# The first four index gathers of a recommendation tower hold one and a half steps each

**Profile.** One profiled execution on the slowest core, in us unless ns is written; L12 is line 12 of the kernel. 1 busy time (PEld: TensorE's weight loads), 2 busy tenths in 40 slices (PEclk: granted clock), 3 DMA queues, 4 the chain that ended last, 5 costly groups with the idle time before them and its releaser, 6 DMA issues.

```text
span 85.9 us, 3194 instructions; the slowest of 8 cores (81.6 to 85.9 us)
## 1 busy us (share of the span) xinstructions
PE 77.1 (90%) x1243; PEld 63.6 (74%) x1243; DVE 57.0 (66%) x91; ACT 37.6 (44%) x107; POOL 26.8 (31%) x30
## 2 busy tenths in 40 slices
PE   1995966996998999999999799999999999999961
PEld 1441546772897686889998599889999999989950
DVE  3735858936999969499977877898988606200030
ACT  4200802402787733566642488258465338030140
POOL 3187750674580383700746301820000000000000
PEclk9999999999999999999999999999999999999999
DMA  0960110011000000069620175116545000000000
GB/s 3 271 172 22 26 28 0 8 28 28 4 22 14 4 21 15 14 164 265 217 51 1 28 210 154 44 20 210 183 128 149 0 0 0 4 8 0 8 0 4
DMA packets 3042, 5.42 MB, mean 63 GB/s; under 512 B 934, under 2 KB 1472, under 8 KB 3028
## 3 DMA queue, kind: packets, MB, share of 16 engines
q1 hardware_dynamic: 2180, 4.13, 16.5%
q0 software_dynamic: 704, 0.64, 3.7%
q10 hardware_dynamic: 144, 0.46, 1.8%
HBM read 5.22 MB, written 0.00 MB: 61 GB/s over the span
## 4 chain that ended last, share of the span: by engine, by line
PE 68%; DVE 10%; issue 8%; DMA 5%; another core or an unknown queue 3%; POOL 2%; ACT 1%; DVEq 0%; ACTq 0%; POOLq 0%
PE banks L366 31%; PE banks L389 22%; DVE products L654 7%; PE banks L472 6%; PE banks L414 5%; DMA rows<-table,row_sb 3%; DMA ids_sb<-ids 2%; PE banks L334 2%; PE banks L456 2%; POOL rows L305 1%; PE banks L486 1%; DVE products L702 1%; DVE cyclic L697 1%; DVE products L704 1%
## 5 line engine op out<-in xcount | busy, mean ns | idle before, releaser
L366 PE MATMUL banks<-diagonal,products 128*64 128x80 f32 (+1 forms) x832 | 33.7, 236 | 2.6 <-issue 1.3
L366 PEld LDWEIGHTS banks<-diagonal,products 128*64 128x64 f32 (+1 forms) x832 | 29.6, 134 | 7.7 <-issue 6.8
L305 POOL DMA_INDIRECT rows<-table,row_sb x22 | 25.8, 1173 | 27.2 <-PE banks L366 16.8
L670 DVE TENSOR_TENSOR t_low<-banks,t_high 128x320 fp32r<-128x320 f32 x36 | 16.6, 487 | 9.2 <-ACT t_high L537 7.2
L537 ACT ACTIVATE t_high<-banks 128x320 fp32r<-128x320 f32 x36 | 15.3, 437 | 14.0 <-PE banks L366 12.4
L664 DVE TENSOR_TENSOR products<-cyclic 128x1638 f32<-128x1638 f32 x10 | 18.6, 1856 | 0.0
L389 PE MATMUL banks<-t_high,w_high 128*128 128x320 f32 (+1 forms) x42 | 13.8, 329 | 0.1
L389 PE MATMUL banks<-t_high,w_low 128*128 128x320 f32 (+1 forms) x42 | 12.9, 307 | 0.0
L389 PE MATMUL banks<-t_low,w_high 128*128 128x320 f32 x36 | 11.1, 307 | 0.0
L654 DVE TENSOR_TENSOR products<-cyclic 128x819 f32<-128x819 f32 x11 | 10.4, 1011 | 0.2
L414 PE MATMUL banks<-t_first,w_sum 128*128 128x320 f32 (+1 forms) x28 | 8.5, 442 | 0.7 <-issue 0.7
(11 more groups left out here) (55 smaller groups left out, 44.7 us busy)
## 6 DMA issues: line engine op xcount, KB each, us to landing
w_sb<-w SPq DMA_DIRECT2D x4, 448.0 KB
top_sb<-top SPq DMA_DIRECT2D x4, 256.0 KB, 2.8
w_part<-pairs_b ACTq DMA_DIRECT2D x1, 448.0 KB
w_part<-pairs_a SPq DMA_DIRECT2D x1, 448.0 KB
w_sb<-w SPq DMA_DIRECT2D x1, 384.0 KB
rows<-table,row_sb POOLq DMA_INDIRECT x22
w_sb<-w SPq DMA_DIRECT2D x1, 320.0 KB
top_dense<-top SPq DMA_DIRECT2D x1, 32.0 KB, 2.7
```

The source lines that it names most:

```text
L305: pool.indirect_dma_start(rows[0:n, m, DIM * q:DIM * (q + 1)], None, table, bass.IndirectOffsetOnAxis(ap=row_sb[0:n, 2 * m + q:2 * m + q + ...
L366: last = nc.tensor.matmul(t_bank[row:row + count, col:col + STEP_COLS], products[:, step % RING, pair:pair + count], diagonal[:, step, :], ...
L670: nc.vector.tensor_tensor(t_low[u % 2][:, c, :], t_bank_of(u, c)[:, 0:COLS], t_high[u % 2][:, c, :], ALU.subtract).then_inc(low_kept, 1)
```

**Timings so far.**

| what | before |
|---|---|
| time, median of 3 runs | 87.42 us (87.2 to 89.53) |
| time of the profiled execution | 87.49 us |
| its span, slowest core (core 5) | 85.9 us |
| spans of cores 0 to 3 / 4 to 7 | 81.6 to 82.3 / 83.5 to 85.9 us |
| busy: TensorE matmul / weight load | 77.1 / 63.6 us |
| busy: VectorE / ScalarE / GpSimd | 57.0 / 37.6 / 26.8 us |
| granted TensorE clock | 1.00 |

**Reference program.**

```python
def _cin_forward(x, Ws):
    x0 = x
    h = x
    outs = []
    for W in Ws:
        h = jnp.einsum('bid,bjd,ijh->bhd', x0, h, W)
        outs.append(h)
    out = jnp.concatenate(outs, axis=1)
    return out.sum(axis=-1)
...
e = jnp.stack([tbl_0[ids[:, 0]], tbl_1[ids[:, 1]], ...], axis=1)     # 512 x 39 x 64
z = _cin_forward(e, (L0_rec_W0, L0_rec_W1))
h = jnp.concatenate([z, dense_ctx], axis=1)
h = jnp.maximum(h @ W_top1 + b_top1, 0.0)
h = jnp.maximum(h @ W_top2 + b_top2, 0.0)
y = h @ W_top3
```

**Change tried.** The first six steps, formerly two sets of three steps with two gathers each, become four sets of one, two, one and two steps with one gather each. A gather still brings 117 rows: the first holds both halves of step 0 and the first half of step 1, the second the other half of step 1 and both halves of step 2. A set is turned by two small matmuls against parts of the identity, one for each half, so that the turn bank holds the first half of step 1 until the second gather has been turned beside it. Later sets are those of before with numbers higher by two. A turn now waits only until the cyclic form of the set in front of it is made, and ScalarE takes the diagonal form from the cyclic one instead of the turn bank. ScalarE makes both forms of the first four sets; of the fifth set VectorE makes the cyclic form. The gathers of the first nine steps are issued without a wait between them, as before.

The loads of W0 are split in two (chunks 0 to 2 and 3 to 6). VectorE adds the first part ahead of the products and the second part, with the sign of the last chunk, after step 3; ScalarE rounds W0 after the copies of the first quad. One copy of the first quad moves from VectorE to ScalarE, and the products of step 5 move behind VectorE's copies. TensorE has warm-up matmuls between the first turns.

```diff
+SETS = TRIOS + 2
...
-TURNS = {(1, 0): 3, (1, 3): 4, (2, 0): 5, (3, 0): 6, (3, 3): 7, (4, 3): 8, (5, 0): 9, (6, 0): 10}
+TURNS = {(1, 3): 6, (2, 0): 7, (3, 0): 8, (3, 3): 9, (4, 3): 10, (5, 0): 11, (6, 0): 12}
...
-FIRST_COPIES = ((5,), (0, 1))
-DVE_COPIES = (2, 3, 4)
-DVE_SPREADS = (1, 2)
+FIRST_COPIES = ((5,), (0, 1), (4,))
+DVE_COPIES = (2, 3)
+DVE_SPREADS = (4,)
+PACKED = 4
...
+W0_SPLIT = 3
+
+
+def first_of(m):
+
+    return (0, 1, 3, 4)[m] if m < PACKED else TRIO * (m - 2)
 
 
 def steps_of(m):
-    return min(TRIO, STEPS - TRIO * m)
+    return (1, 2, 1, 2)[m] if m < PACKED else min(TRIO, STEPS - first_of(m))
+
+
+def set_of(step):
+    return max(m for m in range(SETS) if first_of(m) <= step)
+
+
+def packed(q, m):
+
+    count = (2, 1)[q] if m % 2 == 0 else (1, 2)[q]
+    return slice(0, FEATURES * count) if q == 0 else slice(FEATURES * (TRIO - count), FEATURES * TRIO)
 
...
         def turned_rows(m):
-            return turn_bank[:, 0:steps_of(m) * FEATURES].rearrange("p (t f) -> p t f", f=FEATURES)
+
+            skipped = first_of(m) % TRIO if m < PACKED else 0
+            columns_of = slice(skipped * FEATURES, (skipped + steps_of(m)) * FEATURES)
+            return turn_bank[:, columns_of].rearrange("p (t f) -> p t f", f=FEATURES)
...
+        def cyclic_count(m):
+            return m + 1 - sum(d < m for d in DVE_SPREADS)
...
-            out = cyclic[:, :].rearrange("p (s f) -> p s f", f=CYCLE)[:, TRIO * m:TRIO * m + steps_of(m)]
+            out = cyclic[:, :].rearrange("p (s f) -> p s f", f=CYCLE)[:, first_of(m):first_of(m) + steps_of(m)]
...
-            sp.dma_start(w0_parts[0][:, :, :], pairs_a).then_inc(w0_loaded, 16)
+            sp.dma_start(w0_parts[0][:, 0:W0_SPLIT, :], pairs_a[:, 0:W0_SPLIT, :]).then_inc(w0_loaded[0], 16)
+            sp.dma_start(w0_parts[0][:, W0_SPLIT:, :], pairs_a[:, W0_SPLIT:, :]).then_inc(w0_loaded[1], 16)
...
-            for m in range(TRIOS):
+            for m in range(PACKED):
+                pool.indirect_dma_start(
+                    rows[:, m // 2, DIM * (m % 2):DIM * (m % 2 + 1)], None, table,
+                    bass.IndirectOffsetOnAxis(ap=row_sb[:, m:m + 1], axis=0),
+                ).then_inc(gathered[m], 16)
+            for m in range(2, TRIOS):
...
-                pe.wait_ge(gathered[m], 32)
-                if m >= 1 and m - 1 not in DVE_SPREADS:
-
-                    pe.wait_ge(diagonal_ready, m)
+                pe.wait_ge(gathered[m], 16 if m < PACKED else 32)
                 if m - 1 in DVE_SPREADS:
 
                     pe.wait_ge(early_cyclic, DVE_SPREADS.index(m - 1) + 1)
-                n = steps_of(m) * FEATURES
-                nc.tensor.transpose(turn_bank[:, 0:n], rows[0:n, m, :], ident[0:n, 0:n]).then_inc(turned, 1)
+                elif m >= 1:
+
+                    pe.wait_ge(cyclic_ready, cyclic_count(m - 1))
+                if m >= PACKED:
+                    n = steps_of(m) * FEATURES
+                    nc.tensor.transpose(turn_bank[:, 0:n], rows[0:n, m - 2, :], ident[0:n, 0:n]).then_inc(turned, 1)
+                    return
+                for q in range(2):
+
+                    cols = packed(q, m)
+                    count = cols.stop - cols.start
+                    to = 0 if m % 2 == 0 else FEATURES * (TRIO - count // FEATURES)
+                    last = nc.tensor.matmul(turn_bank[DIM * q:DIM * (q + 1), to:to + count],
+                                            rows[:, m // 2, DIM * (m % 2):DIM * (m % 2 + 1)],
+                                            ident[0:TRIO * FEATURES, cols], start=True, stop=True)
+                last.then_inc(turned, 1)
...
-                            pe.wait_ge(diagonal_ready, step // TRIO + 1)
+                            pe.wait_ge(diagonal_ready, set_of(step) + 1)
...
             turn(0)
-            warm_up(1)
             warm_up(1, 2)
+            turn(1)
+            warm_up(1, 2)
+            turn(2)
             take_t(0, range(WHOLE), (0,))
-            turn(1)
+            turn(3)
             take_t(0, range(WHOLE), (1, 2))
             take_t(0, FIRST_ORDER, (3,))
             take_t(0, (WHOLE,), range(QUAD))
-            turn(2)
             for c in range(CHUNKS):
                 take_first_g(0, c)
-            turn(TURNS[1, 0])
+                if c == 2:
+                    turn(4)
+            turn(5)
             take_t(1, range(*GROUPS[0]), range(QUAD))
             for c in range(*GROUPS[1]):
                 take_t(1, (c,), range(QUAD))
...
+            act.dma_start(w0_parts[1][:, 0:W0_SPLIT, :], pairs_b[:, 0:W0_SPLIT, :]).then_inc(w0_loaded[0], 16)
+            act.dma_start(w0_parts[1][:, W0_SPLIT:, :], pairs_b[:, W0_SPLIT:, :]).then_inc(w0_loaded[1], 16)
...
-                x = cyclic_parts(m)[1] if m in DVE_SPREADS else turned_rows(m)
-                steps = slice(TRIO * m, TRIO * m + steps_of(m))
+                x = cyclic_parts(m)[1]
+                steps = slice(first_of(m), first_of(m) + steps_of(m))
                 if m in DVE_SPREADS:
 
                     act.wait_ge(early_cyclic, DVE_SPREADS.index(m) + 1)
+                else:
+
+                    act.wait_ge(cyclic_ready, cyclic_count(m))
...
             spread(0)
-
-            act.wait_ge(w0_summed, 1)
-            act.activation(w0_high[:, :, :], w0_sum[:, :, :], ACT.Copy).then_inc(w0_high_ready, 1)
-            spread_diagonal(1)
+            spread(1)
+            spread(2)
+            spread(3)
...
-            spread_diagonal(2)
-            spread(TURNS[1, 0])
+            spread_diagonal(4)
+
+            act.wait_ge(w0_summed, 1)
+            act.activation(w0_high[:, :, :], w0_sum[:, :, :], ACT.Copy).then_inc(w0_high_ready, 1)
+            spread(5)
...
-            dve.wait_ge(w0_loaded, 32)
-            nc.vector.tensor_tensor(w0_sum[:, :, :], w0_parts[0][:, :, :], w0_parts[1][:, :, :], ALU.add).then_inc(w0_added, 1)
-
-            dve.wait_ge(w0_added, 1)
-            dve.wait_ge(signs_set, 2 + QUAD)
-            nc.vector.tensor_scalar(w0_sum[:, WHOLE, :], w0_sum[:, WHOLE, :], tail_sign[:, :], 0.0,
-                                    ALU.mult, ALU.add).then_inc(w0_summed, 1)
-
-            def cyclic_count(m):
-                return m + 1 - len(DVE_SPREADS)
+            def sum_weights(first, end, part):
+
+
+                dve.wait_ge(w0_loaded[part], 32)
+                nc.vector.tensor_tensor(w0_sum[:, first:end, :], w0_parts[0][:, first:end, :], w0_parts[1][:, first:end, :],
+                                        ALU.add).then_inc(w0_added, 1)
+
+            sum_weights(0, W0_SPLIT, 0)
...
+                m = set_of(step)
+                if m in DVE_SPREADS:
+
+                    dve.wait_ge(early_cyclic, DVE_SPREADS.index(m) + 1)
+                else:
+
+                    dve.wait_ge(cyclic_ready, cyclic_count(m))
...
-            for step in range(1, TRIO):
+            for step in range(1, QUAD):
                 multiply(step)
-            early_spread(1)
-            for step in range(TRIO, 2 * TRIO):
-                multiply(step)
+            sum_weights(W0_SPLIT, CHUNKS, 1)
+
+            dve.wait_ge(w0_added, 2)
+            dve.wait_ge(signs_set, 2 + QUAD)
+            nc.vector.tensor_scalar(w0_sum[:, WHOLE, :], w0_sum[:, WHOLE, :], tail_sign[:, :], 0.0,
+                                    ALU.mult, ALU.add).then_inc(w0_summed, 1)
+            multiply(QUAD)
             for c in DVE_COPIES:
 
                 dve.wait_ge(t_done, FIRST_ORDER.index(c) + 1)
                 nc.vector.tensor_copy(t_first[0][:, c, :], t_bank_of(0, c)[:, 0:COLS]).then_inc(plain_kept, 1)
+            multiply(QUAD + 1)
             keep_plain_tail(0)
-            early_spread(2)
+            early_spread(4)
             for step in range(2 * TRIO, 3 * QUAD):
                 multiply(step)
...
+    steps = per_sample.reshape(STEPS, 2, FEATURES)
+    columns = []
+    for m in range(PACKED):
+        first = TRIO * (m // 2)
+        order = ((0, 0), (1, 0), (0, 1)) if m % 2 == 0 else ((2, 0), (1, 1), (2, 1))
+        columns.append(np.concatenate([steps[first + t, q] for t, q in order]))
```

More of the change, by code:

```diff
@@ L158, in build @@
         ids_loaded = sem("ids_loaded")
-        w0_loaded = sem("w0_loaded")
+        w0_loaded = [sem(f"w0_loaded{part}") for part in range(2)]
         w1_loaded = sem("w1_loaded")
@@ L164, in build @@
         rows_known = sem("rows_known")
-        gathered = [sem(f"gathered{m}") for m in range(TRIOS)]
+        gathered = [sem(f"gathered{m}") for m in range(SETS)]
         tail_cleared = sem("tail_cleared")
@@ L302, in _ @@
                     pool.wait_ge(t_done, GATHER_AFTER_T[m])
-                n = steps_of(m) * FEATURES
+                n = steps_of(m + 2) * FEATURES
                 for q in range(2):
@@ L307, in _ @@
                         bass.IndirectOffsetOnAxis(ap=row_sb[0:n, 2 * m + q:2 * m + q + 1], axis=0),
-                    ).then_inc(gathered[m], 16)
+                    ).then_inc(gathered[m + 2], 16)
         @block.tensor
```

(30 more changed lines are left out.)

**Forecast.** TensorE bounds 26.9 to 75.3 us; before that, the first gathers and then VectorE do. Gains of 1.05 - 0.2 + 1.0 = 1.85 us take 87.42 to 85.6 us, range 84.0 to 87.4 us.

**Effect.** Run time went up by 2.9%.

| what | before | after |
|---|---|---|
| time, median | 87.65 us (87.2 to 89.53, 4 runs) | 90.16 us (89.62 to 91.0, 4 runs) |
| the same again on another chip | 87.43 us (7 runs) | 90.07 us (89.76 to 90.54, 4 runs) |
| spans, cores 0 to 3 / 4 to 7 | 81.6 to 82.3 / 83.5 to 85.9 us | 84.8 to 88.7 / 81.7 to 83.2 us |
| busy, slowest core: TensorE / VectorE / ScalarE | 77.1 / 57.0 / 37.6 us | 79.7 / 56.5 / 41.3 us |

The change is slower: 1.029 times the time before (95% interval 1.023 to 1.036), and 1.028 (1.021 to 1.036) in the repeat; the forecast was 85.6 us.

The account below looks back on a forecast made before the run.

Parts of the forecast that it names:

- The first product starts at 8.0 us, 1.05 us won: Head, step 0: one gather suffices instead of two, issued 1.45 us earlier, so the first product starts at 8.0, not 9.05 us.
- VectorE's work in the head hardly changes, 0.2 us lost: VectorE before the long TensorE stretch: loses a spread and a copy (0.9 us), gains the second weight sum part (1.1 us).
- About 1.0 of the 2.82 us of stand-still vanishes with the turns further ahead: VectorE stood still 1.12 us ahead of the second spread and 1.70 us ahead of the tail; about 1.0 us would vanish.
- Carried unchanged through the bound stretch: TensorE, busy 47.89 of 48.40 us from 26.9 to 75.3 us, passes the head's 1.85 us gain on unchanged.
- The other side: Strongest way to a slower result: both VectorE stalls stay, another microsecond's wait for weights or split turns cancels the early start; about 87.6 us.

**Why the prediction was wrong.**

The forecast was 85.6 us; the kernel took 90.16 against 87.65 before.

**The main cause.** On the cores of one die, TensorE's matmuls come in small groups and its signals reach the other engines late while GpSimd issues gathers, at 9.7 to 13 us. The kernel before loses time to this; the change put more hand-overs there, above all the fourth turn (the rows of steps 4 and 5), which VectorE's products of step 4 now wait for. That turn's recorded end is 12.08 us on the slowest core, but ScalarE got to spread it only at 15.28 us (11.96 us on a core of the other die), and TensorE then ran 3.4 us at half its clock. When the fifth and sixth gather alone were held until the four turns had been signalled, the fourth turn was signalled by 11.9 us on all eight cores and the kernel took 88.3 us (86.63 to 90.06, on a chip where the kernel before took 87.8) instead of 90.1. With the same two gathers held longer, until step 3's products, the time was 88.65 us, 1.010 times before (1.003 to 1.016), against 1.029 times (1.023 to 1.036) without a hold. So keeping gathers away from the turns took back some 1.7 us of the 2.5 us lost; this is an estimate from the two ratios, taken on different chips, and the rest was not taken apart. That gathers bring the late signals is shown, as they went and moved with the gathers; what in a gather does it stays open.

**"The first product starts at 8.0 us, 1.05 us won": wrong.** On the slowest core it started at 9.05 us, as before; over all eight cores at 8.49 to 9.20 us against 8.95 to 9.75, 0.4 us sooner by the medians. The step took the earlier issue of the first gather (1.45 us ahead of the second) for an earlier landing. But the first gather is the slower one: in the kernel before, on its slowest core, the packets of the second (issued at 5.62 us) ran from 7.19 to 7.72 us and those of the first (issued at 4.17) until 6.86, 2.69 us from issue to last packet against 2.10. So doing without the second was worth some 0.85 us there, an estimate from the ends of their packets. After, the slowest core issued its first gather 0.4 us later, at 4.58 us, as its indices came later, and its packets ran until 7.64 us: it landed at 8.10 us, 3.52 us after its issue, where the second of before had landed at 8.05. The loads of W0 were issued just ahead, and the DMA engines were 0.7 and 0.9 busy in the two slices from 2.2 to 6.7 us. The Trainium skill ("DMA: Bandwidth & Descriptors", "Latency and other measured facts") says that memory answers more slowly under load and that this makes up most of a transfer's fixed cost. The traces agree in direction: in the run with two gathers held until the turns were signalled, a gather issued at 17.51 us, when nothing but gathers was moving, took 2.45 us. No run moved the loads out of the way, so this reason is argued and not shown; the landing time is measured.

**"VectorE's work in the head hardly changes, 0.2 us lost": about right.** On cores without late signals VectorE took 14.07 to 14.85 us from the first product to the end of step 11's products, against 13.98 before, so 0.1 to 0.9 us were lost. With W0 loaded and summed as before but all else changed, the kernel still took 89.43 us, 1.015 times before (1.000 to 1.029).

**"About 1.0 of the 2.82 us of stand-still vanishes with the turns further ahead": wrong, and this set the sign.** The prediction saw that this wait was neither data nor arithmetic, but read it from one core. On the other die of the same run the same operations do not wait at all: it is the disturbance named above, not slack in the hand-over. More turns in front gave it more to delay. Before, VectorE waited 1.12 us for a turn's signal; after, ScalarE waited 3.13 us (5.33 in the profile of an earlier run) for the fourth turn. Setting three of the turns late again did not help either (92.59 us): then VectorE waited on all cores for rows turned too late, and TensorE for the products, 1.80 us on one die and up to 4.09 on the other.

**"Carried unchanged through the bound stretch": right in direction.** TensorE is busy 47.32 of 48.00 us from 30 us on, and what the head (the time before it) loses appears at the end: the same six matmuls stand in the chain of waits 2.8 us later, and the longest span grew by 2.8 us. But VectorE no longer releases that stretch on the slowest core, where the chain stays on TensorE from 8.23 us on, and the clock was not in the sum: 3.4 us at 1.2 GHz followed the gaps.

**The other side, "both stalls stay and VectorE waits another microsecond, 87.6 us"**, came nearer, but its sum ended where the kernel before stood: the stalls grew, and the clock fell behind them.

**What to carry to other kernels.**

Read a wait whose releaser the profile can't name on every core before you count on it: if it exists on one die alone, as here, it may be a disturbance, and work moved into that time is delayed rather than freed. Moving short hand-overs forward into a time when GpSimd issues gathers cost more here than the 0.4 us that the earlier start gave; holding two gathers for 2 to 4 us took most of the loss back, but made their rows late. And take the latency of a transfer from that transfer: the first gather took 3.52 us where the second had taken 2.43.

**What the runs showed of the hardware.**

- While indirect gathers are issued, TensorE on the worst core of one die runs in small groups of matmuls (2, 22, 6 and 3 in one profile, three to five in another) with 0.2 to 0.5 us around them, and the semaphore of the fourth turn is recorded 1.1 to 3.1 us (up to 4.8 in the other profile) after the turn's recorded end on that die. On the other die of the same run it is 0.02 us or less. Which die it is differs by chip; on the chip where both kernels ran side by side it was the same for both.
- The place follows TensorE's program as well as the time: the gaps came after 52 recorded matmuls in the kernel before, 56 after the change, and 62, at 9.1 us instead of 12.3, when the warm-up was cut into many small matmuls. The profile's page shows ten instruction packets of 0.16 MB in all for 1257 matmuls and as many weight loads, so about one packet per 126 matmuls; the second place with gaps lies some 130 matmuls after the first. That hints at the fetching of TensorE's instructions, but weakly: the first of these packets starts at 14.82 us on the slowest core, 2.5 us after its gaps began, and at 13.49 us on a core of the other die, which has no gaps. No run here tested it, and it stays open, as does why one die is spared.
- Neither 117 x 256-byte rows twice on the sync queue nor 2.19 us of memsets on GpSimd brought the late turn back when the gathers were held. What part of a gather's issue does it was not found.
- A delay of 2.8 us of TensorE's next rows in the kernel before, when two of its gathers were held, cost more than itself: the fourteen matmuls after it took 6.67 us, with the granted clock at 0.50 from 17 to 20 us and at 0.65 from 20 to 25 (3.47 us for twelve of them in the kernel before as it was).
